# Two orders of work changed: projections of latent attention one per step and later, and the first layer's turns behind each opening step's products

## The chip, the cores and the metric

The kernel runs on one core of one Trainium2 chip. The metric is the device time of one execution in microseconds (us); lower is better. Times before are three runs; the profile is one more execution of the same program.

## The reference

The reference is a decoder of two layers, each attention, cross-attention and a feed-forward block, with a layer norm over the sum after every block. The batch is 8, the sequence 256, the width 512. What matters here are the first two blocks and the first block of layer two:

```python
x = _layernorm(x + _L0_attn_ref(...))    # attention within blocks of one query row: it comes to
                                         # x @ (summed value weights) @ (summed output weights) + bias
x = _layernorm(x + _L0_xattn_ref(...))   # 16 heads of 128 over 8 key heads, context 256 x 256, mask per batch
...
# _L1_attn_ref, latent attention, 16 heads:
q = (x @ Wqa) @ Wqb                      # per head 64 plain columns and 64 that are rotated
c_kv, k_pe = split(x @ Wkva, 128)        # k_pe rotated, shared by the heads
k_nope, v = split(c_kv @ Wkvb)           # per head
out = softmax(causal(q_full @ k_full.T / sqrt(128))) @ v
y = out.reshape(b, s, 16 * 128) @ Wo
```

## The kernel before

The kernel is one program of several stages, one after the other. Each stage has its own instruction stream for each engine, in an order written out by hand; the streams meet at semaphores only. Products that must be exact to float32 are done in three passes of split operands (high by high, high by low, low by high): ScalarE copies the high part out of PSUM, VectorE subtracts it to get the low part.

**The opening stage** (function `opening_stage`) runs the first layer's attention and the cross-attention together. It goes through steps `i` from -9 to 140. Cross-attention has 128 heads in its loop (4 quarters of the heads, 8 batches, 4 heads each), and one head enters per step; four steps are a unit. In step i TensorE computes: queries of two heads (i even, L649), scores of head i-1 (L666), the step's turns on the two banks `a_ps` (the list `uses[i]`), output products of head i-4 (L681) and, in odd steps from 7, the projections of heads i-7 and i-6 through the output weights (L699).

A turn takes one of the two banks of `a_ps`, in strict alternation, and must wait (`a_bank`) until the turn two before it has been taken out by ScalarE (`a_hi`) or VectorE (`a_out`). There are these kinds: `p`, transposed probabilities of a head (L632); `k` and `v`, keys and values of a unit (L622, L610); and the first layer's turns for one batch, which come in steps of batch b's own: `x0` in step 4b-9 (two transposes of the raw rows, L583), `v0` in 4b-8 (L593), `y0` in 4b-7 (two, L599), and `x` in 4b-3 (two transposes of the normalised rows, L583 again). So a step with i = 1 modulo 4 holds p, x, x, y0, y0, a step with i = 3 modulo 4 holds p, k, x0, x0, and one with i = 0 modulo 4 holds p, v, v0. The last of them is in step 25. ScalarE (function `high`) and VectorE (function `low`, subtraction L848, addition L853 for y0) take the turns out in the same order, and behind them they take the output products out of the one bank `o_ps` (L801, L922, odd steps). Later in the same steps VectorE adds projections to the residual rows, does row statistics and splits x (L959). POOL adds a bias to the raw rows once x0 is transposed and splits the context; SP stores x once it is copied.

**Latent attention** (function `latent_attention_stage`) goes through 8 rounds, one per batch, of `STEPS` = 21 steps. A round begins with the rotated shared keys' transposes (L1420) and the first keys (L1413). In step i TensorE computes scores of head i-1 (L1430), in even steps to 12 the queries of the next pair of heads (L1398; one bank of `s_ps` for the part that VectorE rotates, one of `a_ps` for the plain part), transposed probabilities of head i-3 (L1439), output products of head i-4 (L1449, L1450) into the one bank `o_ps`, keys of a pair in odd steps (L1413), then the next batch's own work where it has any: transposes of x (L1371) in step `X_AT`, latents (L1382) in `L_AT`, first queries in `PAIR_AT`, latent rows (L1390) in `C_AT`. Last in each even step from 6 come the projections of heads i-6 and i-5 (L1461), 12 matmuls of 512 columns. `s_ps` and `a_ps` have two banks each, in turns as above. ScalarE does the exponentials (L1552) and the copies of a turn in the order of its list, and takes a pair of output products at step h+5 (L1568); VectorE masks the scores and finds the greatest (L1663), scales probabilities (L1690, L1692), rotates queries (L1635 to L1643), subtracts for the low part of the outputs (L1705), and finishes the batch before (L1674 and the layer norm) in steps 4, 8, 12 and 13.

Of the kernel before, what the change touches and what calls it, by code (L numbers as in the profile page):

```python
# [16 lines left out]
B, S, D = 8, 256, 512  # L17
QT = S // P
# [313 lines left out]
def opening_stage(core, wv, wo, bv, bo, x_in, xwq, xwk, xwv, xwo, ctx_T, mask_rows, kept, landing, tern, home3):  # L332
# [4 lines left out]
    H, KV, HD, CK = 16, 8, 128, 2  # L337
# [7 lines left out]
    with ExitStack() as ctx:  # L345
# [70 lines left out]
                uses[PER * b - 3].append(("x", b, q))  # L416
            uses[PER * b - 8].append(("v0", b, 0))
        uses[FIRST].append(("sum", 0, 0))
        order = [use for i in steps for use in uses[i]]
        a_at = {use: n for n, use in enumerate(order)}  # L420
        hi_at = {use: n for n, use in enumerate(u for u in order if u[0] in ("p", "k", "v", "x0", "v0", "x"))}
        out_at = {use: n for n, use in enumerate(u for u in order if u[0] not in ("x0", "v0", "x"))}
# [132 lines left out]
        def _(pe):  # L555
# [149 lines left out]
            for i in steps:  # L705
                if 0 <= i < HEADS and i % 2 == 0:
                    queries(i)
                if 1 <= i <= HEADS:
                    scores(i - 1)
                for use in uses[i]:  # L710
                    kind, n, q = use
                    if kind == "p":
                        probabilities_over(use, n)
                    elif kind == "k":
                        keys(use, n)
                    elif kind == "v":
                        values(use, n)
                    elif kind in ("x0", "x"):
                        x_over(use, n, q)
                    elif kind == "v0":  # L720
                        first_values(use, n)
                    elif kind == "y0":
                        first_output(use, n, q)
                    else:
                        summed_rows(use)
                if 4 <= i < HEADS + 4:
                    outputs(i - 4)
                if i % 2 and 7 <= i < HEADS + 7:
                    project(i - 7)
                    project(i - 6)  # L730

        sums_at = {HEADS - 16 + c: [(0, c)] for c in range(tern.chunks)}
        sums_at[HEADS + 1], sums_at[HEADS + 2] = [(1, c) for c in range(4)], [(1, c) for c in (4, 5)]
# [2 lines left out]
        @block.scalar  # L736
        def _(act):
            def high(use):
                kind, n, q = use
                at = a_at[use]  # L740
                act.wait_ge(a_full, at + 1)
                t = a_ps[:, at % 2, :]
                if kind == "p":
                    act.copy(pT[:, n % 2, 0, :, :], t.rearrange("p (k n) -> p k n", k=QT)).then_inc(a_hi, 1)
                elif kind == "k":
                    if n >= 2:

                        act.wait_ge(s_full, (n - 1) * PER)
                    act.copy(kT[:, n % 2, 0, :, :], t.rearrange("p (j n) -> p j n", j=2)).then_inc(a_hi, 1)
                elif kind == "v":  # L750
                    if n >= 2:

                        act.wait_ge(o_full, (n - 1) * 2)
                    act.copy(v[:, n % 2, 0, :, :], t.rearrange("p (k n) -> p k n", k=QT)).then_inc(a_hi, 1)
                elif kind == "v0":
                    if n == 0:
                        act.wait_ge(summed, 3)
                    else:

                        act.wait_ge(a_full, a_at["y0", n - 1, QT - 1] + 1)  # L760
                    act.activation(vT[:, :], t[:, 0:S], ACT.Identity, bias=bv_sum[:, :]).then_inc(a_hi, 1)
                elif kind == "x0":
                    if n and q == 0:

                        act.wait_ge(a_full, a_at["v0", n - 1, 0] + 1)
                    act.copy(x0T[:, :, q * P:(q + 1) * P], t.rearrange("p (k n) -> p k n", k=DK)).then_inc(a_hi, 1)
                else:
                    if n and q == 0:

                        act.wait_ge(x_lo, n)  # L770
                        act.wait_ge(x_kept, n * 16)
                    act.copy(x_raw[:, :, q * P:(q + 1) * P], t.rearrange("p (k n) -> p k n", k=DK)).then_inc(a_hi, 1)

            def rows_high(u):
                if u < B:
                    act.wait_ge(a_hi, hi_at["x", u, QT - 1] + 1)
                else:
                    act.wait_ge(x_back, (u - B + 1) * 16)
                if u >= 2:

                    act.wait_ge(q_full, (u - 1) * 2)
                act.copy(xT[:, u % 2, 0, :, :], x_raw[:, :, :]).then_inc(x_hi, 1)

            for i in steps:
                if 0 <= i < HEADS and i % 2 == 0:
                    act.wait_ge(q_full, i // 2 + 1)
                    act.copy(qT[:, 0, i % 4:i % 4 + 2, :], q_ps[:, :].rearrange("p (h n) -> p h n", h=2)).then_inc(q_hi, 1)  # L787
                if 1 <= i <= HEADS:
                    h = i - 1
                    for q in range(QT):  # L790
                        act.wait_ge(s_out, h * QT + q + 1)
                        act.activation(p[:, h % PR, q, :], ms[:, h % 2, q, :], ACT.Exp, scale=-1.0,  # L792
                                       bias=nmax[:, h % PR, q:q + 1],
                                       accum_out=den[:, h % PR, q:q + 1]).then_inc(exped, 1)
                for use in uses[i]:
                    if use in hi_at:
                        high(use)
                if i % 2 and 4 <= i < HEADS + 4:
                    pair = (i - 4) // 2
                    act.wait_ge(o_full, pair + 1)  # L800
                    act.copy(oT[:, 0, 2 * pair % 4:2 * pair % 4 + 2, :],  # L801
                             o_ps[:, :].rearrange("p (h n) -> p h n", h=2)).then_inc(o_hi, 1)
                if (i + 2) % PER == 0 and 0 <= (i + 2) // PER < UNITS:
                    rows_high((i + 2) // PER)
                for g, c in parts[i]:
                    if c == 0:
                        act.wait_ge(raw_kv, (g + 1) * 32)
                        if g:

                            act.wait_ge(a_full, a_at["v", g * B - 1, 0] + 1)  # L810
                    elif c == 2:
                        act.wait_ge(raw_q, (g + 1) * 16)
                        if g:

                            act.wait_ge(q_full, g * B * 2)
                    elif c == 6:
                        act.wait_ge(raw_o, (g + 1) * 16)
                        if g:

                            act.wait_ge(y_full, g * B * QT)  # L820
                    act.copy(part(wh, c), part(landing, c)).then_inc(w_hi, 1)
                for n, c in sums_at.get(i, ()):
                    tern.sum_chunk(act, n, c)
            for n, c in sums_behind:
                tern.sum_chunk(act, n, c)

        @block.vector
        def _(dve):
# [61 lines left out]
            for i in steps:  # L890
                if 1 <= i <= HEADS:
                    h = i - 1
# [13 lines left out]
                if 2 <= i < HEADS + 2:  # L906
# [5 lines left out]
                        ts = dve.tensor_scalar(p[:, h % PR, q, :], p[:, h % PR, q, :], den[:, h % PR, q:q + 1],  # L912
                                               some[:, h // PER % B:h // PER % B + 1], ALU.mult, ALU.mult)
                    ts.then_inc(p_full, 1)
                for use in uses[i]:
                    if use in out_at:
                        low(use)
                if i % 2 and 4 <= i < HEADS + 4:
                    pair = (i - 4) // 2
                    two = slice(2 * pair % 4, 2 * pair % 4 + 2)  # L920
                    dve.wait_ge(o_hi, pair + 1)
                    dve.tensor_tensor(oT[:, 1, two, :], o_ps[:, :].rearrange("p (h n) -> p h n", h=2),  # L922
                                      oT[:, 0, two, :].bitcast(F32), ALU.subtract).then_inc(o_out, 1)
                u, part_of = (i - 10) // PER, (i - 10) % PER
                if i >= 10 and u < UNITS:
                    b = u % B
# [278 lines left out]
def latent_attention_stage(core, weights, rope_cos, rope_sin, turn_cos, turn_sin, tables_at, axial):  # L1205
# [11 lines left out]
    STEPS = H + 5  # L1217
    END_AT = (4, 8, 12, 13)

    X_AT, L_AT, PAIR_AT, C_AT = H - 1, H, H + 2, H + 4  # L1220
    ROPE_STEPS = 2 * QT
    ROPE_BEFORE = 2 * QT
    with ExitStack() as ctx:
# [79 lines left out]
            uses[2 * j - 2].append(("here", "nope", j))  # L1303
        for h in range(H):
            uses[h + 3].append(("here", "pT", h))
        uses[X_AT] += [("next", "x", q) for q in range(QT)]
        uses[L_AT] += [("next", "l", j) for j in range(0, QL + 1, 2)]
        uses[PAIR_AT].append(("next", "nope", 0))
        NOPE0 = H + QT + (QL + 1) // 2
        a_turns = Turns(NOPE0 + 1, uses)  # L1310
# [31 lines left out]
        def s_turn(b, use):  # L1342
            return s_turns.at(b, use), s_turns.bank(b, use)
# [13 lines left out]
        def _(pe):  # L1357
# [108 lines left out]
            def round_of(b):  # L1466
# [3 lines left out]
                for i in range(STEPS):  # L1470
                    if 1 <= i <= H:
                        scores(b, i - 1)
                    for use in s_turns.steps[i]:
                        if use[1] == "pair" and use[0] == "here":
                            pair_queries(b, s_turn(b, use), nope_turn(b, use[2]), use[2])
                    if 3 <= i < H + 3:
                        probabilities_over(b, i - 3)
                    if 4 <= i < H + 4:
# [3 lines left out]
                    if has(b, "next"):  # L1482
# [5 lines left out]
                        for use in s_turns.steps[i]:  # L1488
                            if use[0:2] == ("next", "pair"):
                                pair_queries(b + 1, s_turn(b, use), nope_turn(b + 1, use[2]), use[2])  # L1490
                            if use[1] == "c":
                                latent_rows(s_turn(b, use), use[2])
                    if i >= 6 and i % 2 == 0:
                        project(b, i - 6)
                        project(b, i - 5)


            weights["wvbT"].wait(pe)
# [13 lines left out]
            for b in range(0, B - 1):  # L1512
                round_of(b)
            round_of(B - 1)

        @block.scalar
        def _(act):
# [1269 lines left out]
```

## Time and profile before

| | |
|---|---|
| median of 3 runs | 2649.25 us |
| lowest and highest run | 2644.78 and 2649.96 us |
| profiled execution, its time | 2647.49 us |
| its span, first to last instruction | 2645.4 us |
| mean granted TensorE clock | 0.964 |

Busy time of an engine is the union of its instructions' spans. A share of the whole span is an average over stages with different limits, so the rows further down are taken stretch by stretch. The opening stage lies from 0 to about 863 us, its first-layer turns in the first 255; latent attention's rounds lie from 1187.7 to 1882.

### The profile page before, as it was taken

How to read it: one execution, taken by the hardware profiler on the slowest of the kernel's cores; microseconds unless marked ns; L12 is line 12 of the kernel's file. 1: busy time of each engine (PE TensorE's matmuls, PEld its weight loads, DVE VectorE, ACT ScalarE, POOL GpSimd, SP SyncE). 2: the span in 40 equal slices, each digit the busy share in tenths (PEclk: the TensorE clock that was granted, in tenths of full speed). 3: DMA queues.
4: the chain of work that ended last, by engine and by line, in shares of the span. 5: the costliest groups of instructions: out<-in, count | busy, mean ns of one | idle time of the engine just before them, and what ended most of it. 6: DMA issues, size and time to landing. Idle time of an engine off the chain costs nothing. (4 is left out here: it accounts for less than half of the span.)

```text
span 2645.4 us, 41662 instructions
## 1 busy us (share of the span) xinstructions
PE 2372.8 (90%) x15214; PEld 1934.7 (73%) x15230; DVE 1773.8 (67%) x4744; ACT 1274.8 (48%) x3127; POOL 318.5 (12%) x885
## 2 busy tenths in 40 slices
PE   5888999999999899979999999999689999995797
PEld 4667999999987799948878887888466666663354
DVE  5656766767777766647665766576566666666797
ACT  2434544545445611126444554455265555564675
POOL 3221000000000000000000000000132222220343
PEclk8999999999999899999999999999899999998899
DMA  4100111210202120000000000000100000012000
GB/s 171 65 25 28 45 69 37 76 37 33 80 25 96 72 83 1 1 5 1 1 1 1 1 1 1 1 1 1 60 5 5 5 5 5 5 65 84 9 25 32
DMA packets 41753, 83.62 MB, mean 32 GB/s; under 512 B 4816, under 2 KB 18384, under 8 KB 40400
## 3 DMA queue, kind: packets, MB, share of 16 engines
q1 hardware_dynamic: 41552, 80.96, 8.6%
q8 instruction: 123, 2.02, 0.3%
q14 instruction: 78, 0.64, 0.1%
HBM read 72.57 MB, written 8.39 MB: 31 GB/s over the span
## 5 line engine op out<-in xcount | busy, mean ns | idle before, releaser
L2243 DVE TENSOR_REDUCE s_nmax<-s_a_ps 128x2 f32<-128x512 f32 x256 | 171.8, 679 | 134.9 <-PE s_a_ps L2001 133.3
L792 ACT ACTIVATE s_p<-s_ms,s_nmax 128x256 f32<-128x256 f32 x256 | 128.5, 503 | 188.3 <-DVE s_nmax L899 188.3
L899 DVE CUSTOM_DVE_ANT_0 s_ms<-s_s_ps,s_bias 128x256 f32<-128x256 f32 x256 | 97.9, 420 | 179.2 <-PE s_s_ps L666 178.8
L1552 ACT ACTIVATE l_wo_w<-l_wo_w,s_nmax 128x128 f32<-128x128 f32 (+1 forms) x256 | 114.4, 448 | 197.3 <-DVE s_nmax L1663 196.9
L649 PE MATMUL s_q_ps<-s_xT,s_wh 128*128 128x256 f32 x1024 | 189.4, 285 | 0.0
L1041 PE MATMUL s_h_ps<-s_xh,s_t 128*128 128x256 f32 x704 | 175.3, 286 | 5.6 <-DVE s_t L1131 4.9
L2109 ACT ACTIVATE s_pT<-s_s_ps 128x512 f32<-128x512 f32 x256 | 150.9, 604 | 57.5 <-PE s_s_ps L2014 55.5
L699 PE MATMUL s_y_ps<-s_wh,s_oT 128*128 128x512 f32 x512 | 174.5, 402 | 0.0
L1041 PE MATMUL s_h_ps<-s_xl,s_t 128*128 128x256 f32 x704 | 173.8, 284 | 0.0
L649 PEld LDWEIGHTS s_q_ps<-s_xT,s_wh 128*128 128x128 f32 x1024 | 165.3, 193 | 6.0 <-issue 0.5
L2001 PE MATMUL s_a_ps<-s_kTz,s_qTx 128*128 128x256 f32 x512 | 142.0, 361 | 9.2 <-DVE s_nmax L2243 6.7
L649 PE MATMUL s_q_ps<-s_xT,s_wl 128*128 128x256 f32 x512 | 145.7, 284 | 0.0
L1041 PEld LDWEIGHTS s_h_ps<-s_xh,s_t 128*128 128x128 f32 x704 | 134.2, 191 | 14.1 <-issue 9.1
L787 ACT CAST s_qT<-s_q_ps 128x512 fp32r<-128x512 f32 x64 | 37.7, 589 | 208.2 <-PE s_q_ps L649 208.2
L2001 PEld LDWEIGHTS s_a_ps<-s_kTz,s_qTx 128*128 128x128 f32 x512 | 86.7, 199 | 69.7 <-issue 45.1
L1041 PEld LDWEIGHTS s_h_ps<-s_xl,s_t 128*128 128x128 f32 x704 | 134.4, 191 | 2.1
L1099 ACT ACTIVATE s_u<-s_h_ps,s_scale 128x256 f32<-128x256 f32 x88 | 41.8, 475 | 186.8 <-PE s_h_ps L1041 184.4
L666 PE MATMUL s_s_ps<-s_kT,s_qT 128*128 128x256 f32 x768 | 116.6, 288 | 13.6 <-DVE s_qT L904 13.2
L1705 DVE TENSOR_TENSOR s_ol<-s_o_ps,s_oh 128x512 fp32r<-128x512 f32 x64 | 44.2, 691 | 124.7 <-ACT s_oh L1568 124.4
L2014 PE MATMUL s_s_ps<-s_qTm,s_kTz 128*128 128x256 f32 x512 | 122.9, 323 | 1.9 <-ACT s_pT L2109 1.2
L681 PE MATMUL s_o_ps<-s_pT,s_v 128*128 128x256 f32 x768 | 121.3, 293 | 1.9 <-DVE s_oT L922 1.2
L1663 DVE CUSTOM_DVE_ANT_0 l_wo_w<-s_s_ps,s_bias 128x128 f32<-128x128 f32 (+1 forms) x256 | 80.3, 353 | 55.5 <-PE s_s_ps L1430 54.3
(332 smaller groups left out, 6802.6 us busy)
## 6 DMA issues: line engine op xcount, KB each, us to landing
s_x_raw<-kept SPq DMA_DIRECT2D x24, 512.0 KB, 3.3
s_c_in<-in_ctx_T SPq DMA_DIRECT2D x32, 256.0 KB, 2.6
l_wqb_w<-in_l_xwq SPq DMA_DIRECT2D x4, 1024.0 KB, 7.2
l_wqb_w<-in_l_xwo SPq DMA_DIRECT2D x4, 1024.0 KB, 9.4
kept<-s_x_raw SPq DMA_DIRECT2D x8, 512.0 KB, 2.6
l_wo_w<-in_l_wo SPq DMA_DIRECT2D x1, 4096.0 KB, 19.5
quant_raw<-in_l_w1T SPq DMA_DIRECT2D x2, 2048.0 KB, 8.6
quant_raw<-in_l_w2T SPq DMA_DIRECT2D x2, 2048.0 KB, 9.1
```

Of the source, the lines that this page charges most:

```text
L649: mm = pe.matmul(q_ps[:, j % 2 * S:(j % 2 + 1) * S], weight(of, "q", k, slice(j * HD, (j + 1) * HD)), xT[:, u % 2, by, k, :], start=(k == ...
L666: mm = pe.matmul(s_ps[:, h % 2, q * S:(q + 1) * S], qT[:, of, h % 4, q * P:(q + 1) * P], kT[:, u % 2, by, h % PER // 2, :], start=(n == 0) ...
L681: mm = pe.matmul(o_ps[:, h % 2 * S:(h % 2 + 1) * S], v[:, u % 2, of, k, j * HD:(j + 1) * HD], pT[:, h % 2, by, k, :], start=(k == 0 and n ...
L699: mm = pe.matmul(y_ps[:, q, :], oT[:, of, h % 4, q * P:(q + 1) * P], weight(by, "o", j, slice(0, D)), start=(j == 0 and n == 0), stop=(j = ...
L792: act.activation(p[:, h % PR, q, :], ms[:, h % 2, q, :], ACT.Exp, scale=-1.0, bias=nmax[:, h % PR, q:q + 1], accum_out=den[:, h % PR, q:q ...
L899: dve.tensor_tensor_reduce(ms[:, h % 2, q, :], s_ps[:, h % 2, q * S:(q + 1) * S], bias[:, h // PER % B, :], -SCALE, 3.0e38, ALU.add, ALU.m ...
L1041: mm = pe.matmul(h_ps[:, f % 2, n * S:(n + 1) * S], t[:, k, f * P:(f + 1) * P], xp[:, k, :], start=(k == 0 and xp is xh), stop=(k == DK - ...
L1552: act.activation(p[:, h % PR, causal(q)], ms[:, h % 2, causal(q)], ACT.Exp, scale=-1.0, bias=nmax[:, h % PR, q:q + 1], accum_out=den[:, h ...
L2001: mm = pe.matmul(a_ps[:, n % 2, q * S:(q + 1) * S], qTx[:, g % 2, pair, q * P:(q + 1) * P], kTz[:, GH * g + 2 * pair + e, :], start=True, ...
L2014: mm = pe.matmul(s_ps[:, n % 2, k * S:(k + 1) * S], kTz[:, GH * g + 2 * pair + e, k * P:(k + 1) * P], qTm[:, g % 2, pair, :], start=True, ...
L2109: act.activation(pT[:, j % GH, :, :], s_ps[:, j % 2, :].rearrange("p (k n) -> p k n", k=QT), ACT.Exp).then_inc(s_out, 1)
L2243: dve.tensor_reduce(nmax[:, g % 2, :, 2 * pair + e], a_ps[:, n % 2, :].rearrange("p (q k) -> p q k", q=QT), AX_X, ALU.max, negate=True).th ...
```

## The change

In the opening stage each step's list of turns is split in two. Turns of the kinds p, k and v (`first_uses`) keep their place. The first layer's turns (`last_uses`: x0, v0, y0, x and one sum) come behind the output products and projections on TensorE, and behind the taking of the output products on ScalarE and VectorE. The order of the turns on the two banks is the same list as before, since p, k and v already came first in a step.

In latent attention the projections are no longer two heads at the end of every even step. One head is projected per step, 8 steps after it entered (head i-8 in step i), right behind scores and queries and ahead of the transposed probabilities. The heads 13, 14 and 15 (`LATE` = 3) are projected in steps 0, 1 and 2 of the next round, or after the loop in the last round. The next batch's two x transposes go to steps 14 and 15 (both were in 15), its two groups of latents to steps 16 and 17 (both were in 16).

```diff
-        order = [use for i in steps for use in uses[i]]
+        first_uses = {i: [use for use in uses[i] if use[0] in ("p", "k", "v")] for i in steps}
+        last_uses = {i: [use for use in uses[i] if use[0] not in ("p", "k", "v")] for i in steps}
+        order = [use for i in steps for use in first_uses[i] + last_uses[i]]
...
# TensorE, opening
-                for use in uses[i]:
+                for use in first_uses[i]:
...
+                if 4 <= i < HEADS + 4:
+                    outputs(i - 4)
+                if i % 2 and 7 <= i < HEADS + 7:
+                    project(i - 7)
+                    project(i - 6)
+                for use in last_uses[i]:
...
-                if 4 <= i < HEADS + 4:
-                    outputs(i - 4)
-                if i % 2 and 7 <= i < HEADS + 7:
-                    project(i - 7)
-                    project(i - 6)
# ScalarE, opening (VectorE the same with low and out_at)
-                for use in uses[i]:
-                    if use in hi_at:
-                        high(use)
+                for use in first_uses[i]:
+                    high(use)
                 if i % 2 and 4 <= i < HEADS + 4:
...
+                for use in last_uses[i]:
+                    if use in hi_at:
+                        high(use)
# latent attention
-    X_AT, L_AT, PAIR_AT, C_AT = H - 1, H, H + 2, H + 4
+    X_AT, L_AT, PAIR_AT, C_AT = H - 2, H, H + 2, H + 4
+    PROJECT_AFTER = 8
+    LATE = H + PROJECT_AFTER - STEPS
...
-        uses[X_AT] += [("next", "x", q) for q in range(QT)]
-        uses[L_AT] += [("next", "l", j) for j in range(0, QL + 1, 2)]
+        for q in range(QT):
+            uses[X_AT + q].append(("next", "x", q))
+        for j in range(0, QL + 1, 2):
+            uses[L_AT + j // 2].append(("next", "l", j))
...
# TensorE, behind scores and queries
+                    if b and i < LATE:
+                        project(b - 1, H - LATE + i)
+                    if i >= PROJECT_AFTER:
+                        project(b, i - PROJECT_AFTER)
...
# TensorE, end of a step
-                    if i >= 6 and i % 2 == 0:
-                        project(b, i - 6)
-                        project(b, i - 5)
...
             round_of(B - 1)
+            for h in range(H - LATE, H):
+                project(B - 1, h)
```

## Rows read from the trace of the kernel before

**Rows 1.** The page: busy time of each engine, share of the span, instructions.
```profile
PE 2372.8 (90%) x15214; PEld 1934.7 (73%) x15230; DVE 1773.8 (67%) x4744; ACT 1274.8 (48%) x3127; POOL 318.5 (12%) x885
```

**Rows 2.** Busy time by stretch: length, engines, granted clock, DMA.
```profile
0.00:255.00 255.00, 192.22 (x1202) 157.93 (x1203) 151.85 (x367) 93.77 (x219) 60.96 (x132) 0.91 0.21 74
255.00:863.00 608.00, 587.67 (x4151) 541.26 (x4150) 431.66 (x1211) 297.48 (x776) 45.99 (x46) 0.99 0.16 54
...
1187.70:1882.00 694.30, 645.47 (x3846) 563.05 (x3846) 452.10 (x1661) 351.06 (x1206) 0.00 (x0) 1.00 0.02 6
```

**Rows 3.** Waits of TensorE, 66 to 253 us: total, times, longest.
```profile
PE s_a_ps L583 <- DVE s_pT L848: 27.3, 11, 3.3
PE s_a_ps L593 <- DVE s_pT L848: 5.7, 5, 1.1
```

**Rows 4.** Timeline, opening steps 3, 12 and 13: start, length, engine, operation.
```profile
69.60 1.94 PE L583 MATMUL s_a_ps<-ident,x 128*128 128x128 f32 x8 [2.41 <-DVE s_pT L848]
...
146.53 0.98 PE L681 MATMUL s_o_ps<-s_pT,s_v 128*128 128x256 f32 x6
...
150.34 0.69 DVE L848 TENSOR_TENSOR s_pT<-s_a_ps,s_pT 128x512 fp32r<-128x512 f32 x1 [0.44 <-ACT s_pT L744]
...
151.18 0.63 PE L583 MATMUL s_a_ps<-ident,x 128*128 128x128 f32 x4 [2.07 <-DVE s_pT L848]
151.64 2.03 PE L599 MATMUL s_a_ps<-s_wo_sum,s_vT 128*128 128x512 f32 x4
...
151.84 0.58 ACT L772 COPY s_x_raw<-s_a_ps 128x512 f32<-128x512 f32 x1 [1.05 <-PE s_a_ps L583]
```

**Rows 5.** Busy time by stretch, two opening units and one stretch inside the second.
```profile
134.60:168.80 34.20, 27.24 (x188) 23.32 (x188) 19.59 (x52) 13.23 (x32) 6.82 (x15) 1.00 0.07 23
168.80:206.10 37.30, 30.33 (x188) 25.13 (x188) 19.50 (x52) 13.23 (x32) 6.81 (x15) 0.91 0.06 22
...
170.40:173.80 3.40, 3.40 (x11) 2.73 (x10) 1.98 (x3) 0.89 (x2) 3.32 (x3) 0.50 0.00 0
```

**Rows 6.** Waits of TensorE in latent attention, 1187.7 to 1882 us.
```profile
PE s_o_ps L1449 <- DVE s_ol L1705: 19.5, 17, 1.2
PE s_s_ps L1398 <- DVE s_nmax L1663: 11.4, 23, 1.6
PE s_a_ps L1371 <- ACT l_wo_w L1547: 10.0, 7, 1.4
PE s_s_ps L1430 <- ACT s_kT L1560: 3.5, 8, 0.4
...
PE s_y_ps L1461 <- DVE s_ol L1705: 1.4, 1, 1.4
```

**Rows 7.** Timeline of TensorE, steps 7 and 8 of the fourth round.
```profile
1476.98 0.82 PE L1430 MATMUL s_s_ps<-s_kT,l_wo_w 128*128 128x128 f32 x4
...
1482.73 0.48 PE L1461 MATMUL s_y_ps<-s_woh,s_oh 128*128 128x512 f32 x1
...
1485.35 0.39 PE L1461 MATMUL s_y_ps<-s_woh,s_ol 128*128 128x512 f32 x1
1485.57 0.82 PE L1430 MATMUL s_s_ps<-s_kT,l_wo_w 128*128 128x128 f32 x4
```

**Rows 8.** Timeline at the end of the third round.
```profile
1450.16 0.53 PE L1461 MATMUL s_y_ps<-s_woh,s_oh 128*128 128x512 f32 x1
...
1450.50 0.29 DVE L1618 COPY s_c<-s_s_ps 128x128 f32<-128x128 f32 x1
...
1451.54 0.20 DVE L1627 COPY l_wo_w<-l_wo_w 128x64 f32<-128x64 f32 x1
...
1453.06 0.38 PE L1420 MATMUL s_a_ps<-ident,l_wo_w 128*128 128x128 f32 x2
```

**Rows 9.** Timeline of VectorE, first operation of two rope rotations, steps 4 and 6.
```profile
1467.24 0.42 DVE L1635 TENSOR_TENSOR l_wvbT_w<-s_s_ps,s_cosT 128x256 f32<-128x256 f32 x1
...
1474.31 0.42 DVE L1635 TENSOR_TENSOR l_wvbT_w<-s_s_ps,s_cosT 128x256 f32<-128x256 f32 x1
```

More of the change, by code:

```diff
@@ L715, in _ @@
                         keys(use, n)
-                    elif kind == "v":
+                    else:
                         values(use, n)
-                    elif kind in ("x0", "x"):
+                if 4 <= i < HEADS + 4:
[4 more added lines that the diff above has]
+                for use in last_uses[i]:
+                    kind, n, q = use
+                    if kind in ("x0", "x"):
                         x_over(use, n, q)
@@ L914, in _ @@
                     ts.then_inc(p_full, 1)
-                for use in uses[i]:
-                    if use in out_at:
-                        low(use)
+                for use in first_uses[i]:
+                    low(use)
                 if i % 2 and 4 <= i < HEADS + 4:
@@ L923, in _ @@
                                       oT[:, 0, two, :].bitcast(F32), ALU.subtract).then_inc(o_out, 1)
+                for use in last_uses[i]:
+                    if use in out_at:
+                        low(use)
                 u, part_of = (i - 10) // PER, (i - 10) % PER
```

## Prediction

> **What bounds the kernel now.** I read the page first: TensorE is busy for 90% of the span [rows 1]. One table by stretch then says where it is not busy: 63 of the first 255 us, against 20 of the 608 after them; in latent attention some 49 of 694 [rows 2]. The change touches these two stretches and moves no arithmetic from one engine to another, so only idle time of TensorE and time at its lower clock can come or go. The chain of waits, on TensorE and one stretch at a time, names who ends that idle time [rows 3, 6], and the timeline shows one pass of each pattern [rows 4, 7 to 9].
>
> In the opening stage, 11 waits of 27.3 us stand in front of transposes of x (L583) and 5 of 5.7 us in front of L593, all ended by VectorE's L848 [rows 3]. Rows 4 show one, the row at 151.18: the second turn of x needs the bank that still holds the probabilities; VectorE subtracts their low part from 150.34 to 151.03, and TensorE goes on at 151.18, after 2.07 us with nothing to do. It stands in program order before output products and projections that need none of this. VectorE is not the bound: it works 19.6 of the 34.2 us of such a four-step unit [rows 5].
>
> In latent attention the waits are shorter and of four kinds [rows 6]: output products on the one o bank until VectorE has taken the pair before (19.5 us in 17), rope queries on a scores bank (11.4 in 23), the second x transpose on ScalarE (10.0 in 7), first scores on ScalarE's copy of the rotated keys (3.5 in 8); one last wait of 1.4 closes the stage.
>
> A gap understates its wait. A projection matmul lasts 0.39 us but the next group's first one starts 0.22 after it [rows 7]: 0.17 us of each matmul is covered by its successor in a stream, and is lost too where TensorE stops. The Trainium skill (Trainium Kernel Development and Optimization, Performance Expectations) likewise warns that matmul busy time misjudges the distance to the limit because matmuls are pipelined. By the visible gaps alone my two gross sums would be 30.6 and 34.4 us; with the rows' 0.17 they are those below.
>
> **The opening order.** The order of turns on the two banks stays: p, k and v already came first in a step. What moves is output products, projections and the taking of o, which now come ahead of x0, v0, y0 and x on all three engines. Only steps 4 to 25 hold both. Of the 11 waits of L583 one (2.4 us, step 3 [rows 4]) comes before any output product and stays. So 24.9 + 5.7 us in 15 waits, plus 15 x 0.17 = 2.5: 33.1 us can go.
>
> What stays of it:
> - Where x0 and x stand (odd steps), an output product (0.98 less 0.17, so 0.8 us [rows 4]) and from step 7 two projections come between. Twelve 512-column matmuls of the same kind take 2.84 [rows 7], so the cover is 3.6 us against waits of at most 3.3 + 0.17 [rows 3]. Step 5 has only the 0.8: about 1.4 stays.
> - v0 stands in an even step with one output product: of 1.1 + 0.17 some 0.5 stays, five times: 2.5.
> - A new wait: y0's first turn takes the bank of x's first turn. Now ScalarE copies that during the stall; afterwards x, x, y0 follow each other, and y0 waits for one copy of 0.58 less what the second transpose covers: 0.4, five times: 2.0. Queued behind y0 on VectorE are the row statistics and the next step's scores; the next queries on TensorE (24 matmuls) cover them. If they didn't, their cost would be that of rival 2.
> - VectorE gets each unit 4 us earlier and falls behind at its busiest step (residual rows, splits of x): I give it 0.9 per unit, 4.5 in all, between nothing and twice that.
> - Other queues: POOL's addition of the bias waits for x0's turns and SP's store of x for x's copies. Both come some 4 us later in a unit. POOL's result is first read by y0, two steps on (17 of the 34.2 us); its next split of the context, queued behind, is read later still; SP's next context load is for keys a whole unit away. I cost them at nothing; without that room it would be up to 4 us per unit, most of the gain.
>
> Left: 10.4, so 22.7 us gained.
>
> **The clock.** The unit from 168.8 to 206.1 took 37.3 us, its neighbour with the same 188 matmuls 34.2; it ran at a mean of 0.91, and one stretch inside it, right behind an L583 wait, at 0.50 [rows 5], the lower level of 1.2 GHz. Two such falls cost 3.1 us there, 1.55 each. Four falls begin at waits that the edit covers; equal waits in the neighbour brought none, so I count two: 3.1 us (bounds 0 and 6.2). The opening gains **26 us**, between 12 (twice as much stays, no clock) and 35 (only the 1.4 and the 2.5 stay, all four falls go).
>
> **The latent order.** Each step from 8 on gets one head's projection, ahead of the probabilities' transposes, where every second step had two at its end; heads 13 to 15 go to steps 0 to 2 of the next round. x goes to steps 14 and 15, the latents to 16 and 17. No instruction of SP or POOL is moved past, and none is added.
> - Gone: of L1449, L1371, L1430 and L1461 34.4 us in 33 waits [rows 6], with 33 x 0.17 it is 40.0. The o bank now has a projection (half of 2.84: 1.42), scores and a transpose between the pairs. Two x turns no longer meet in one step. Head 13's products lie in front of the first scores. I leave 0.4 per round where the closing normalisation holds VectorE, and 0.4 in round 0, which inherits no heads: 36.4 gone.
> - New at each round's end: the rotated rows (L1420) follow the last latent rows with no projection between. TensorE is free at 1450.16, VectorE's last rope copy ends at 1451.74, now under twelve projection matmuls [rows 8]: 1.6 us, 7 times: 11.2. Behind L1420 wait ScalarE's key copies and with them the first scores.
> - Steps 3 to 7 have no projection; before, steps 0 to 5 had none. There VectorE sets the pace: rope to rope is 7.07 us for two steps [rows 9], while TensorE needs 8.59 with two projections, 5.75 without [rows 7]. Two and a half pairs of steps at 1.32 are 3.3 us per round; now it is 1.9 (11.4 over 8 rounds, and three times 0.17). So +1.4, 7 times: 9.8. The heads in steps 0 to 2 make VectorE's chain start later; bounds for this term are 0 (chain starts no later) and 22 (rival 1).
> - Round 0 loses the two projections of step 6, which stood under VectorE's chain: 2.8.
> - The latents' later second half costs nothing: ScalarE's copies and VectorE's split have head 10's projection (1.42), a transpose and an output product over them. Without that cover it would be about 1.5 per round.
>
> Net: 36.4 - 11.2 - 9.8 - 2.8 = **12.6 us**, between 0 and 29 (40.0 less 11.2).
>
> **Sum.** 26 + 12.6 = 38.6 us off the profiled execution's 2647.5, so 2609. The median of the three runs is 1.8 above that execution, 0.07%, under the 0.2% (5 us) that a measurement can tell from nothing; I leave it out.
>
> **Rivals.**
> 1. *VectorE sets the latent round.* The three heads delay its chain by 3 x 1.42 = 4.3 us per round, nothing in steps 3 to 11 makes that up, and the waits that vanish later (36.4 over 8 rounds, 4.6 each) are eaten. The stage gains nothing: 2647.5 - 26 = 2621. For it: VectorE already paces steps 2 to 6 (L1398's waits). Against: it is busy 452 of 694 us [rows 2]. Chance 0.17.
> 2. *The opening's stalls move to VectorE.* The gain falls to its lower bound of 12: 2647.5 - 12 - 12.6 = 2623. For it: everything there ended on L848. Against: its 19.6 of 34.2 us. Chance 0.13.
> 3. *Nearly all cover holds* (35 and 29): 2583. It needs VectorE's chain not to move, against rows 9. Chance 0.07.
> 4. *The clock turns it round: slower.* If in rounds 1 to 7 each of five waits that I expect or leave (one of L1420, three of L1398, one of L1449) brought a fall, as at 170.4 us in the opening, 35 x 1.55 = 54 us would be added: 2663. From 25 falls on the gain is gone, from 28 on it is a loss over 0.2%. The Trainium skill (TensorE: Matmul & The Clock Gate, A second HAM failure mode: psum-queue depth-cycling) speaks for it: a TensorE that idles briefly and often between groups on PSUM banks can swing between its clock levels. This trace disagrees at today's gaps: the stage has 56 of these waits [rows 6] and a mean of 1.00 [rows 2]. Chance 0.03.
>
> **How the numbers follow.** The forecast, 2609, has 0.57; its own range is 2596 to 2620. About 0.03 is left for gains that meet again in a later wait, within 0.2% of before. Rivals 1 and 2 lie at 2621 and 2623, so 2590 to 2626 holds the forecast, both of them and part of rival 3's side. Faster by over 0.2%: 0.94; within it 0.03; slower 0.03.
>
> **What would show it.** In the profile after: L583 under 4 us of waits in the opening (the one of step 3 and step 5's rest) and L593 about 2; a wait in front of L599 of some 0.4; the unit of 34.2 us near 30; no clock at the lower level near 170 or 187. In latent attention: L1449, L1371 and L1461 nearly without waits, a new wait of about 1.6 in front of L1420 once a round, L1398 with more than its 11.4, rounds 1.6 us shorter in the mean. I am wrong if L1398 or the scores wait much over 3 us per round, if L666 or L632 take over the opening's waits, or if the lower clock appears in latent attention.

## The result and the profile after

The changed kernel takes 2581.27 us (median of 4 runs, 2575.94 to 2582.82) against 2649.40 for the kernel before: a ratio of 0.9743, 95% interval 0.9725 to 0.9761. That is 68 us faster. The forecast was 39 us, and 2581 lies below the low end of its range, 2590: the direction is right, the size is not. The profiled execution took 2575.94 us, its span is 2573.8.

In the code after, lines of the opening stage are 2 to 6 higher (L583 is L585, L593 is L595, L599 is L601, L848 is L854), those of latent attention 12 on TensorE (L1398 is L1410, L1420 is L1432, L1430 is L1442, L1439 is L1451, L1449 is L1461) and 15 on VectorE (L1635 is L1650, L1663 is L1678).

The page's busy line; it answers to [rows 1]:

```profile
PE 2352.5 (91%) x15230; PEld 1924.2 (75%) x15230; DVE 1779.1 (69%) x4744; ACT 1275.9 (50%) x3127; POOL 319.7 (12%) x885
```

Busy time by stretch, for [rows 2] (length, then TensorE, weight loads, VectorE, ScalarE, GpSimd, granted clock, DMA), and one opening unit for [rows 5]:

```profile
0.00:227.00 227.00, 187.11 (x1242) 156.73 (x1243) 156.76 (x370) 93.40 (x220) 61.05 (x132) 0.95 0.24 84
227.00:830.00 603.00, 582.58 (x4112) 536.34 (x4110) 431.16 (x1209) 297.00 (x775) 46.12 (x46) 0.99 0.16 55
1152.70:1811.00 658.30, 636.77 (x3846) 559.06 (x3846) 452.56 (x1661) 352.76 (x1206) 0.00 (x0) 1.00 0.02 6
126.40:154.60 28.20, 26.99 (x190) 23.27 (x188) 21.05 (x52) 13.07 (x33) 6.91 (x15) 1.00 0.08 29
```

The unit fell from 34.2 to 28.2 us. In latent attention the same 3846 matmuls as in [rows 2] stand in 658.3 us: 21.5 of them without a matmul, where it was 48.8.

The waits of TensorE, first from 64 to 227 us for [rows 3], then in latent attention for [rows 6] (total, times, longest; one row of the second answer belongs to the next stage):

```profile
PE s_a_ps L585 <- DVE s_pT L854: 4.5, 2, 2.4
PE s_a_ps L595 <- DVE s_pT L854: 3.6, 5, 1.9
PE s_s_ps L668 <- DVE s_qT L910: 2.1, 5, 0.4
PE s_a_ps L601 <- ACT s_x_raw L776: 1.3, 4, 0.3
...
PE s_a_ps L1432 <- DVE l_wo_w L1642: 11.1, 8, 1.8
PE s_s_ps L1410 <- DVE s_nmax L1678: 6.6, 11, 1.6
PE s_a_ps L1451 <- ACT l_wo_w L1559: 4.8, 8, 0.6
...
PE s_s_ps L1442 <- ACT s_kT L1575: 0.4, 1, 0.4
```

L583's 27.3 us are 4.5, and the waits on the o bank (L1449), on the second x transpose (L1371) and at the stage's end (L1461) are gone. New is L1432 in front of the rotated rows, once a round. L1410 waits less than before (6.6 us, from 11.4), where the forecast said more. POOL and SP, whose later start was costed at nothing, end none of the opening's waits.

Stage lengths, worked out from the traces of all runs. "Opening" is from the first queries to the last opening projection, "rounds" from the first rotated row to the last projection of latent attention, "one round" a round in the middle:

| kernel | median us | ratio to before, 95% | opening | rounds | one round |
|---|---|---|---|---|---|
| before | 2649.4 | | 818.4 | 693.4 | 87.8 |
| changed | 2581.27 | 0.9743 [0.9725, 0.9761] | 786.7 | 657.9 | 83.3 |
| e1, opening alone | 2617.71 | 0.9886 [0.9871, 0.9900] | 787.5 | 692.8 | |
| e2, latent alone | 2609.72 | 0.9858 [0.9844, 0.9873] | 812.7 | 658.7 | 83.3 |
| e3, heads at home | 2586.11 | 0.9766 [0.9750, 0.9782] | 786.8 | 665.2 | 84.4 |
| e4, head before the rows | 2581.62 | 0.9751 [0.9735, 0.9767] | 786.7 | 658.1 | 83.2 |
| e5, next batch's turns spread alone | 2612.47 | 0.9871 [0.9857, 0.9886] | 787.8 | 687.1 | 87.0 |
| e6, later but two at a time | 2597.43 | 0.9813 [0.9797, 0.9830] | 787.8 | 674.0 | 85.6 |
| e7, normalisation moved | 2569.95 | 0.9711 [0.9695, 0.9727] | 788.1 | 647.3 | 81.8 |
| e8, head behind the rows | 2572.91 | 0.9719 [0.9705, 0.9734] | 786.8 | 648.1 | 81.9 |
| e9, e7 and e8 | 2562.36 | 0.9680 [0.9664, 0.9697] | 787.6 | 637.6 | 80.4 |
| e10, TensorE's order alone | 2582.24 | 0.9753 [0.9736, 0.9769] | 788.0 | 658.7 | 83.3 |

All other stages stay within 3 us. So of the 71.6 us between the two spans 31.7 lie in the opening and 35.5 in latent attention; forecast were 26 and 12.6. The other 4.4 lie outside these two stretches. The profiled execution is also 5 us under the median of its kernel; by the medians the gain is 68.

### The profile page after: what moved, and what is told of

Read it like the earlier page. It is cut to its first block and busy times, and to the rows that moved or that the text cites. A ratio compares the mean times of both kernels' runs of the same rounds, so it can differ in the third digit from the quotient of the medians.

```text
span 2573.8 us, 41678 instructions
## 1 busy us (share of the span) xinstructions
PE 2352.5 (91%) x15230; PEld 1924.2 (75%) x15230; DVE 1779.1 (69%) x4744; ACT 1275.9 (50%) x3127; POOL 319.7 (12%) x885
## 5 line engine op out<-in xcount | busy, mean ns | idle before, releaser
L668 PE MATMUL s_s_ps<-s_kT,s_qT 128*128 128x256 f32 x768 | 117.0, 288 | 13.6 <-DVE s_qT L910 13.2
L668 PEld LDWEIGHTS s_s_ps<-s_kT,s_qT 128*128 128x128 f32 x768 | 100.4, 190 | 23.6 <-DVE s_qT L910 19.7
L1473 PE MATMUL s_y_ps<-s_woh,s_oh 128*128 128x512 f32 x256 | 114.4, 447 | 0.0
```

Source lines behind the costliest of these rows:

```text
L668: mm = pe.matmul(s_ps[:, h % 2, q * S:(q + 1) * S], qT[:, of, h % 4, q * P:(q + 1) * P], kT[:, u % 2, by, h % PER // 2, :], start=(n == 0) ...
L1473: mm = pe.matmul(y_ps[:, q, :], of[:, h % 4, q * P:(q + 1) * P], by[:, h, :], start=(h == 0 and n == 0), stop=(h == H - 1 and n == 2))
```

## The experiments

**e1 and e2: each half by itself.** e1 has the opening of the changed kernel and the latent attention of before; e2 the reverse. Each takes back one half of the diff ahead of the prediction:

```diff
# e1, latent attention (x, latents and the heads behind the loop likewise)
-    X_AT, L_AT, PAIR_AT, C_AT = H - 2, H, H + 2, H + 4
+    X_AT, L_AT, PAIR_AT, C_AT = H - 1, H, H + 2, H + 4
...
-                    if i >= PROJECT_AFTER:
-                        project(b, i - PROJECT_AFTER)
...
+                    if i >= 6 and i % 2 == 0:
+                        project(b, i - 6)
+                        project(b, i - 5)
...
# e2, opening; ScalarE and VectorE likewise
-                for use in first_uses[i]:
+                for use in uses[i]:
...
```

> The opening's new order alone, latent attention as before. Theory A (the two parts add up, and most of what the prediction missed lies in latent attention): 2649 less 32 us, so 2617, ratio 0.988, opening stage ending near 831 us, latent rounds unchanged at 693 us. Rival (latent attention gained only the 13 us of the prediction, the rest is the opening's or the clock's): 2594, ratio 0.979.

> Latent attention's new order alone, opening as before. Theory A: 2649 less 36 us, so 2613, ratio 0.986; rounds of 83.3 us instead of 87.8. Rival (the prediction's own sum for latent attention): 2636, ratio 0.995.

Measured: 2617.71 and 2609.72, 29.5 and 37.5 us off before's 2647.22 on that chip; together 67, the change has 68. The halves add up, and latent attention is the larger one, as theory A has it. e2 shows one thing more. Its opening is that of before, and took 5.7 us less. Two stretches of e2's profile, to be held against [rows 5]:

```profile
168.90:203.10 34.20, 27.22 (x188) 23.31 (x188) 19.75 (x52) 13.23 (x32) 6.83 (x15) 1.00 0.07 24
170.40:173.80 3.40, 3.40 (x20) 2.84 (x19) 2.21 (x3) 0.98 (x2) 3.32 (x3) 1.00 0.00 0
```

The unit that took 37.3 us in the profile of before takes 34.2 here, and nothing in it runs at the lower clock, though its waits are nearly the same (28.3 us in 11 for L583). So the order alone does not bring the falls; that part of before's time is put down to the execution that was profiled.

**e3: heads 13 to 15 back in their own round.** They are projected behind the latent rows of the last step, not in steps 0 to 2 of the next round.

```diff
-                    if b and i < LATE:
-                        project(b - 1, H - LATE + i)
...
+                    if i == STEPS - 1:
+                        for h in range(H - LATE, H):
+                            project(b, h)
...
```

> Changed kernel, but heads 13 to 15 are projected at the end of their own round, behind the latent rows, and not in steps 0 to 2 of the next. Theory A (the three late heads fill time in which TensorE would wait for VectorE anyway, so the steps without projections cost little): the 1.3 us wait in front of the rotated rows goes, but steps 0 to 7 are without projections, the rope queries wait 2 to 3 us more per round, and 4.3 us of products come at the end: rounds about 84.4 instead of 83.3, 8 us slower than the changed kernel, 2589. Rival (the prediction's: the heads in steps 0 to 2 hold VectorE's chain back): 1.6 us per round gained at the rotated rows and nothing lost, 11 us faster, 2570.

Measured: 2586.11 and rounds of 84.4 us, 1.1 longer than in the changed kernel, as theory A has it. Its price for the rope queries was too high: they wait 12.8 us in all where the changed kernel has 6.6, so 0.8 us a round more and not 2 to 3. Waits of e3's TensorE in latent attention:

```profile
PE s_s_ps L1410 <- DVE s_nmax L1677: 12.8, 25, 1.6
PE s_a_ps L1451 <- ACT l_wo_w L1558: 4.8, 8, 0.6
PE s_s_ps L1442 <- ACT s_kT L1574: 3.5, 8, 0.4
PE s_a_ps L1432 <- DVE l_wo_w L1641: 1.3, 1, 1.3
```

The wait at the rounds' ends (L1432) is gone but for the first, and L1410 and L1442 are back near what [rows 6] show for L1398 and L1430. So the three late heads were standing on waits in steps 0 to 4.

**e4: one of these heads ahead of the rotated rows.** Head 13 goes in front of L1432, heads 14 and 15 to steps 0 and 1.

```diff
             def round_of(b):
+                if b:
+                    project(b - 1, H - LATE)
...
-                    if b and i < LATE:
-                        project(b - 1, H - LATE + i)
+                    if b and i < LATE - 1:
+                        project(b - 1, H - LATE + 1 + i)
```

> Changed kernel, but head 13 is projected ahead of the rotated rows' transposes, heads 14 and 15 in steps 0 and 1. Theory A (the wait in front of the rotated rows is a plain loss of 1.33 + 0.17 us per round): head 13 fills it, 7 x 1.5 = 10 us faster than the changed kernel, 2571, rounds near 81.8, if step 2 without a head costs nothing. Rival (the wait only moves: step 2 has no head, VectorE's ropes end the waits in front of the rope queries instead): within 3 us of the changed kernel, 2579 to 2584.

Measured: 2581.62, rounds of 83.2. Theory A missed; the wait only moved. In e4's latent attention L1432 keeps its first wait alone, and L1410 waits 10.2 us for VectorE's greatest scores (s_nmax) where the changed kernel has 6.6 (the 2.0 us for s_lTl stand ahead of the first round, in the changed kernel too):

```profile
PE s_s_ps L1410 <- DVE s_nmax L1680: 10.2, 18, 1.6
...
PE s_s_ps L1410 <- DVE s_lTl L1664: 2.0, 1, 2.0
PE s_a_ps L1432 <- DVE l_wo_w L1644: 1.3, 1, 1.3
```

These visible waits grow by less than L1432's shrink, so the lengths say it better. From the fourth round's first transpose to its fifth queries (step 8) e4 takes 26.55 us with two heads in that part, the changed kernel 26.63 with three: the head that left step 2 saved nothing there.

**e5: only the next batch's turns spread.** The opening is the new one, x stands in steps 14 and 15, the latents in 16 and 17, and the projections are two at the end of every even step as before.

```diff
-                    if b and i < LATE:
-                        project(b - 1, H - LATE + i)
-                    if i >= PROJECT_AFTER:
-                        project(b, i - PROJECT_AFTER)
...
+                    if i >= 6 and i % 2 == 0:
+                        project(b, i - 6)
+                        project(b, i - 5)
...
-            for h in range(H - LATE, H):
-                project(B - 1, h)
```

> New opening, latent attention as before but for the next batch's rows: x transposes in steps 14 and 15, latents in 16 and 17; projections stay two at a time in even steps from 6. Theory A (each wait is a loss of its own): the 1.42 + 0.17 us wait of the second x transpose goes 7 times, 11 us faster than the opening alone, rounds 86.2, 2607. Rival (the output products' wait on the o bank in the same steps takes its place): within 4 us of the opening alone, 2614 to 2618.

Measured: 2612.47, rounds of 87.0, between the two theories: 0.8 us a round where the gone wait of the second x transpose promised 1.4. The rival's mechanism did not come either: the waits on the o bank (L1459 here) became fewer, 10 of 11.4 us where there were 17 of 19.5. With the projections where they were, new waits take most of the gain back: 0.9 in front of the probabilities' transposes (L1449 here), and 1.0 in front of the first queries until VectorE has split the latents (L1408):

```profile
PE s_s_ps L1408 <- DVE s_lTl L1657: 9.2, 8, 2.0
PE s_a_ps L1449 <- ACT l_wo_w L1557: 6.0, 7, 0.9
```

**e6: the projections later, but two at a time.** Heads i-8 and i-7 stand in even steps; 14 and 15 go to step 1 of the next round.

```diff
-    LATE = H + PROJECT_AFTER - STEPS
+    LATE = 2
...
-                    if b and i < LATE:
-                        project(b - 1, H - LATE + i)
-                    if i >= PROJECT_AFTER:
+                    if b and i == 1:
+                        project(b - 1, H - 2)
+                        project(b - 1, H - 1)
+                    if i >= PROJECT_AFTER and i % 2 == 0:
                         project(b, i - PROJECT_AFTER)
+                        project(b, i - PROJECT_AFTER + 1)
```

> Changed kernel, but still two heads at a time: heads i-8 and i-7 in even steps from 8 behind scores and queries, heads 14 and 15 in step 1 of the next round. Theory A (what pays is where the products stand, ahead of the output products and in the first steps; not one head per step): rounds 83.9, the 0.4 us wait of the first scores back as step 0 has no head, 4 us slower than the changed kernel, 2585. Rival (spreading them one per step is what pays): waits of output products on the o bank come back, rounds 85 or more, 2593.

Measured: 2597.43, rounds of 85.6. Theory A missed, and the rival is right in its number but not in its reason: no wait on the o bank came back. Against e5 the later place is worth 1.4 us a round; one head per step instead of two, with a third late head, gives 2.3 more; these two were not taken apart. e6's L1410 waits 10.5 us for s_nmax, where the changed kernel has 6.6, and its first scores (L1442) wait in every round again, 3.5 us in all.

**e7 and e8: the two waits that the changed kernel has left.** e7 moves the four parts of the closing normalisation on VectorE away from the steps in which its queries are late. e8 puts the projection of step 20 behind the latent rows, where TensorE would stand before the rotated rows; no other step gives a head up for it.

```diff
# e7
-    END_AT = (4, 8, 12, 13)
+    END_AT = (7, 13, 14, 15)
# e8
-                    if i >= PROJECT_AFTER:
+                    if PROJECT_AFTER <= i < STEPS - 1:
                         project(b, i - PROJECT_AFTER)
...
+                    if i == STEPS - 1:
+                        project(b, i - PROJECT_AFTER)
```

> Changed kernel, but the closing work of the batch before on VectorE stands in steps 7, 13, 14 and 15 instead of 4, 8, 12 and 13. Theory A (VectorE's work sets the pace in steps 3 to 7, a loss of some 1.2 us per two steps without projections): 1.28 us less ahead of the fourth rope, so the waits of 0.33 and 0.60 us go, rounds 82.1, 8 us faster than the changed kernel, 2573. Rival (the pace there is a chain over ScalarE's copies, not VectorE's load): rounds 83.3, 2581.

> Changed kernel, but head 12's projection in step 20 stands behind the latent rows instead of ahead of them; steps 0 to 2 keep their heads. Theory A (the 1.33 us wait of the rotated rows is a plain loss, and in the run with head 13 there it came back only because step 2 was left without a head): rounds 82.0, 9 us faster than the changed kernel, 2572. Rival (ropes in the first steps end the time whatever TensorE does there): rounds 83.2 as in that run, 2581.

Measured: 2569.95 and 2572.91, rounds of 81.8 and 81.9. In e7 the waits of L1410 and L1451 are gone after the first round, and L1432's stay; in e8 it is the other way round. First e7's rows of latent attention, then e8's:

```profile
PE s_a_ps L1432 <- DVE l_wo_w L1642: 10.6, 8, 1.3
PE s_s_ps L1410 <- DVE s_nmax L1678: 4.3, 4, 1.6
PE s_s_ps L1410 <- DVE s_lTl L1662: 2.0, 1, 2.0
PE s_a_ps L1451 <- ACT l_wo_w L1559: 0.5, 1, 0.5
```

```profile
PE s_s_ps L1410 <- DVE s_nmax L1680: 6.6, 11, 1.6
PE s_a_ps L1451 <- ACT l_wo_w L1561: 4.8, 8, 0.6
PE s_a_ps L1432 <- DVE l_wo_w L1644: 1.3, 1, 1.3
```

**e9: both.**

> The changed kernel with both single edits that gained alone: the closing normalisation's four parts at steps 7, 13, 14 and 15 (alone: latent rounds 657.9 to 647.3 us) and head 12's products behind the latent rows (alone: 657.9 to 648.1). Theory A: they remove two different losses, VectorE's lateness in steps 4 to 7 and the wait for the rotated rows at the round's end, so both gains stand in full: latent rounds of about 637.5 us, 80.5 each, and a time of about 2561 us. Rival: a TensorE that comes earlier to the round's end only meets VectorE's chain of rope copies earlier, and most of the second gain is a wait again (in front of the rotated rows or of the rope queries): rounds of 646 us or more in sum, time about 2569 us.

Measured: 2562.36, rounds of 637.6 us in sum, 80.4 each, within 0.1 of theory A. This is the fastest kernel of the study, 0.9680 of before [0.9664, 0.9697]; it is 19 us under the changed one by the medians, 17 by the two ratios. No wait of TensorE returns from round to round; these five rows, most of them of the first round, are all:

```profile
PE s_s_ps L1410 <- DVE s_nmax L1680: 4.3, 4, 1.6
PE s_s_ps L1410 <- DVE s_lTl L1664: 2.0, 1, 2.0
PE s_a_ps L1432 <- DVE l_wo_w L1644: 1.4, 1, 1.4
PE s_a_ps L1451 <- ACT l_wo_w L1561: 0.5, 1, 0.5
PE s_s_ps L1442 <- ACT s_kT L1577: 0.4, 1, 0.4
```

**e10: the new opening order on TensorE alone.** ScalarE and VectorE take turns and output products in the order of before.

```diff
# ScalarE; VectorE the same with low and out_at
-                for use in first_uses[i]:
-                    high(use)
+                for use in uses[i]:
+                    if use in hi_at:
+                        high(use)
...
-                for use in last_uses[i]:
-                    if use in hi_at:
-                        high(use)
```

> The changed kernel, but in the opening stage only TensorE has the new order: ScalarE and VectorE take the first layer's turns ahead of the output products, in the old order of their lists. Theory A: what stood in the way was TensorE's own program order, and the one o bank has a whole step until the next products, so the opening (first queries to last projection) stays within 5 us of the changed kernel's 786.7, and the time near 2578 us. Rival: the taking of the output products now stands behind turns of x and y0 that TensorE itself makes later, and the next output products (L683) wait for the o bank, 1 to 3 us in each of five units: opening 795 to 802 us, time about 2587 to 2593 us.

Measured: 2582.24, an opening of 788.0 us. Theory A held: what stood in the way was TensorE's own order. There is no wait on the o bank among e10's rows from 64 to 227 us:

```profile
PE s_a_ps L585 <- DVE s_pT L852: 4.7, 2, 2.5
PE s_s_ps L668 <- DVE s_qT L908: 4.6, 6, 2.4
PE s_a_ps L595 <- DVE s_pT L852: 3.0, 5, 0.7
PE s_a_ps L601 <- ACT s_x_raw L776: 1.3, 4, 0.3
```

The 2.4 us of L668 stands at 64.25 us, ahead of the first unit with products; the changed kernel has a wait of that size just outside its window, at 61.77.

## Why the prediction was wrong

The step that failed is "Steps 3 to 7 have no projection": its +1.4 us a round, 9.8 in all, for VectorE's pace. With the heads in steps 0 to 2 that part of a round came out 1.25 us shorter than before. The pace itself is as forecast. The first operations of two rope rotations in the changed kernel, for [rows 9]:

```profile
1419.54 0.42 DVE L1650 TENSOR_TENSOR l_wvbT_w<-s_s_ps,s_cosT 128x256 f32<-128x256 f32 x1
...
1426.61 0.42 DVE L1650 TENSOR_TENSOR l_wvbT_w<-s_s_ps,s_cosT 128x256 f32<-128x256 f32 x1
```

They are 7.07 us apart again. What failed is the reckoning around it: I charged the steps that lose their projections, and took the heads of steps 0 to 2 only for something that makes VectorE's chain late. The start of the fifth pair of queries (step 8) shows what they do. TensorE's rows of before, of the changed kernel and of e3, in this order:

```profile
1479.52 0.47 PE L1398 MATMUL s_s_ps<-s_lTh,s_wqbh 128*128 128x256 f32 x1
```

```profile
1403.74 0.44 PE L1432 MATMUL s_a_ps<-ident,l_wo_w 128*128 128x128 f32 x2 [1.33 <-DVE l_wo_w L1642]
...
1430.37 0.39 PE L1410 MATMUL s_s_ps<-s_lTh,s_wqbh 128*128 128x256 f32 x1
```

```profile
1412.16 0.27 PE L1432 MATMUL s_a_ps<-ident,l_wo_w 128*128 128x128 f32 x1
...
1423.29 0.39 PE L1410 MATMUL s_s_ps<-s_lTh,s_wqbh 128*128 128x256 f32 x1 [0.64 <-DVE s_nmax L1677]
...
1437.17 0.39 PE L1410 MATMUL s_s_ps<-s_lTh,s_wqbh 128*128 128x256 f32 x1
```

Counted in the fourth round from its first transpose (1453.06 for before, [rows 8]; 1401.48 for e9), and with 1.42 us taken off for each head projected in that part (half of the 2.84 in the prediction, [rows 7]), a round splits so:

| | before | changed | e3 | e9 |
|---|---|---|---|---|
| to the fifth queries | 26.46 | 26.63 | 25.01 | 25.31 |
| heads in it | 2 | 3 | 0 | 3 |
| less these heads | 23.6 | 22.4 | 25.0 | 21.0 |
| rest of the round, less its heads | 41.4 | 38.2 | 36.6 | 36.7 |

- **Steps 0 to 7.** e3 shows the forecast's 1.4 exactly: 25.0 against 23.6 where no head stands there. But the three heads of the changed kernel take 4.26 us and put the fifth queries off by only 1.62. The other 2.6 went into waits that TensorE had anyway: the first scores on the key copies, and the rope queries of steps 2 and 4. In e3's fourth round these can be seen for 0.43, 0.34 and 0.64 us; the rest of the 2.6 lies in TensorE's busy time. So the part is 1.25 us shorter, not 0.8 longer (+1.4, less the 0.6 that L1430 was booked at). Seven times 2.05 us are 14.3 of the 23 that latent attention was off. In e9, with the closing normalisation out of these steps as in e7, another 1.3 us goes.
- **Gone later in the round.** 41.4 to 36.6 (e3 has no wait at its end) are 4.8 us. The forecast had 3.9 for such a round: its visible waits of 1.18, 1.42 and 1.16, 0.17 for each, less 0.4. Six rounds make some 5. The 0.4 was left for the closing normalisation; the wait that shows it, L1451's 0.6 (e7 moves the normalisation, and it goes), stands 24.2 us into the round and so in the part above. The rest, some 0.5 us a round, says that the stops cost more than I counted.
- **The rotated rows.** 38.2 less 36.6 is 1.6 us, the forecast's number: 1.33 can be seen and the rest is hidden in busy time. e8 shows that it is a plain loss and removes it; e4 that it turns into other waits if the cover is a head that steps 0 to 2 needed.
- **First and last round.** 89.8 became 84.4, and 76.8 became 73.6 with the three late heads behind the loop. On equal work (3 heads, 4.26 us) that is 1.1 and 7.5 shorter. The forecast's terms, taken with the waits that these two rounds had, give 0.7 longer and 4.3 shorter. The first round of before holds a fall of the clock near 1201 us; e1's, with the same order and no fall, is 0.8 shorter, so that much is the clock. Of the 3.2 in the last round 2.05 are the part up to the fifth queries, counted above; what else made it shorter I did not take apart.
- **0.17 us hidden by each wait.** Too little. e1's rounds have the order of before and no fall of the clock; TensorE is busy there for 644.4 us. In the changed kernel the same 3846 matmuls take 636.8: 7.6 us less over 31 fewer waits, 0.25 each. The trace agrees with the rule of the Trainium skill named with the 0.17 (Trainium Kernel Development and Optimization, Performance Expectations): busy time itself moved, though no matmul went.
- **The opening's order.** Forecast 22.7, and the direction of every term was right but one. What stayed is 2.2 visible at step 5 (forecast 1.4; it was 2.2 before, so the one output product covered nothing), 3.6 at L595 (2.5; 1.9 of it in step 4, where e1 and e10, with the same order on TensorE, have 0.4), 1.3 plus the hidden part at L601 (2.0). VectorE's lateness of 4.5 did not come: each later unit has waits of 0.43, 0.33 and 0.43 us (L595, L601 and L668, which also waited before) and nothing else, while VectorE is busy 21.1 of its 28.2 us. Against e2, which has the order of before without those falls, the opening is 26.0 us shorter; by the scores of step 31 it was 28.3, and part of the difference is a fall of the clock that the changed kernel has later on.
- **The clock.** Two falls of four were counted, 3.1 us. The first of the four, at 85.1 us in before, stands at the wait of step 5, which stayed, and the changed kernel has it too, at 83.6. The other three are gone: none is left in the changed kernel between 100 and 260 us. But e2 lost them as well, without the new order. The openings of before and e2, in the same order, differ by 5.7 us, which I put down to four falls in before's profile, these three and one later. So of the 31.7 us of the opening I count 5.7 as the clock, inside the bound of 6.2 but put down to the execution and not to the change, and 26.0 as the order.

Of the rivals, the first falls with the table: the heads moved the third queries by 1.56 us, not 4.3. The second falls with the unit's 28.2. The third, nearly all cover holding, gave 2583 and came nearest, but by luck: it needed the loss in steps 3 to 7 to be nothing, and that part became shorter. The fourth falls too: the mean clock of latent attention is 1.00 with 28 waits left, as it was with the 56 of [rows 6], so nothing here shows the swing of the clock that the Trainium skill (TensorE: Matmul & The Clock Gate, A second HAM failure mode: psum-queue depth-cycling) describes for frequent short stops.

## What to carry to other kernels

When work moves from one part of a loop to another, measure both parts from start to start of the same instruction, before and after, with the moved work taken off; a sum of visible waits on one side and a pace on the other counts the same loss by two measures. Work that can go anywhere (here a head's projection) belongs where TensorE would stand anyway: three heads cost 1.6 us where there were waits and 4.26 where there were none, and e8 gains by the same means, and e9 with it. A wait that is to be covered needs cover that no other wait was using, which is the difference between e4 and e8.

## What the hardware showed that was not expected

The clock's falls are not a property of the order alone. With the same order and nearly the same waits, the profile of before has three of them between 100 and 260 us, and that of e2 none; in the ten profiles with the new order there is none there either. Others do return: all twelve profiles have one near 85 us. Two of the three, in before's profile (the last number but two is the granted clock; 0.50 would be the lower level, 1.2 GHz, throughout):

```profile
187.50:191.00 3.50, 3.50 (x7) 1.38 (x6) 0.69 (x1) 0.58 (x1) 0.00 (x0) 0.52 0.40 154
252.00:256.00 4.00, 4.00 (x13) 3.17 (x12) 0.69 (x1) 0.70 (x2) 0.00 (x0) 0.57 0.61 197
```

A fall costs about 1.55 us, as in the prediction. In the opening's later part, where both kernels run the same order, before and the changed kernel each have one such fall in one step (10.9 us where its like took 9.4), not the same step, and e2 has none. In the other nine profiles with the new order it is the changed kernel's step in eight, and another in e10. A difference of 2 to 6 us between two single profiles can therefore be this alone, and is no evidence for an order; the forecast had put 3.1 us of it to the change's account. What sets where a fall comes stays open here.
